# Rotary operands shared out over three engines, and a last layer that starts before the last attention is projected

### Which function is being tuned?

```python
# layer 1: q and one shared kv are projected, rotated and, for kv, normalised per head of 8 features
q = split_heads(x @ Wq.T); kv = split_heads(x @ Wkv.T)
q  = q * cos + rotate_half(q) * sin
kv = kv * cos + rotate_half(kv) * sin
lkv = (kv - mean(kv)) / sqrt(var(kv) + 1e-5) * ln_g + ln_b        # both keys and values
# ... causal softmax attention with q * SCALE, output @ Wo.T + bo
# layer 7
x = x + attention(layernorm(x), w_attn) @ w_proj.T
# layer 8
h = layernorm(x)
scores = softmax(h @ gate_w.T + gate_b); top_v, top_i = top_k(scores, 2)
for e in range(8):
    gate = (top_i == e).sum(-1) * top_v.sum(-1)
    inter = h @ wi.T + bi + (h @ lora_A[e].T) @ lora_B[e].T
    out += gate[..., None] * (relu(inter) @ wo.T + bo)
x = x + out
```

### Which lines change?

The operands of the rotary layer become a function of their own. VectorE keeps the products with cosine and sine, the sum for k, the mean, the centring, the variance, the root's refinement and the scaling of k. GpSimd gets the sum for q, the gain and shift of the values, the rest of q behind its high part, and the lowest parts as before. ScalarE gets the square for the variance; it also applies the gain and shift of k while it reads the turned k from PSUM, and writes both the full-width and the bf16 copy of q and k, four instructions where there were two.

The last attention gets an `Early`: its weights of the last layer are loaded, and batch 0 is projected, normed and turned, between the attention's own instructions. Projection of batch 1, routing by halves of 8 tiles and the last layer's chunks then stand in one stage, `stage_ending`. The class `Lora` holds the same operations as the stages before, by half or by chunk: `logits`, `route_scores` and `route_picks` the routing of one half, `low` one chunk of the low-rank product, `choose` and `multiply` the picked rows, `up_base`, `up_first`, `up_second` and `down` the matmuls of one of a chunk's four hidden blocks. Its chunks are written out where the kernel before had a loop.

```diff
+            def mean_of(c):
+                dve.wait_ge(multiplied.sem, multiplied.at(c + 1))
+                k = features(rotated[:, c % 2, 1, :, :])
+                dve.tensor_tensor(k, half_of(by_cos, c, 1), half_of(by_sin, c, 1), ALU.add).then_inc(k_step.sem, 1)
+                dve.wait_ge(k_step.sem, k_step.at(K_STEPS * c + 1))
+                dve.tensor_reduce(heads(mean), k.rearrange("p j d g -> p j g d"), AX.X, ALU.add).then_inc(k_step.sem, 1)
+                dve.wait_ge(k_step.sem, k_step.at(K_STEPS * c + 2))
...
+                dve.wait_ge(k_step.sem, k_step.at(K_STEPS * c + 3))
+                dve.tensor_tensor(features(k_tok[:, c % 2, :, :]), features(rotated[:, c % 2, 1, :, :]), wide(mean),
+                                  ALU.subtract).then_inc(k_step.sem, 1)
...
+            def variance(c):
+                dve.wait_ge(squared.sem, squared.at(c + 1))
+                dve.tensor_reduce(heads(var), features(square[:, :, :]).rearrange("p j d g -> p j g d"), AX.X,
+                                  ALU.add).then_inc(k_step.sem, 1)
+                dve.wait_ge(k_step.sem, k_step.at(K_STEPS * c + 5))
+                dve.tensor_scalar(shifted[:, :], var[:, :], 1.0 / DH, 1e-5, ALU.mult,
+                                  ALU.add).then_inc(var_step.sem, 1)
...
+                kn = features(k_tok[:, c % 2, :, :])
+                dve.tensor_tensor(kn, kn, wide(rstd), ALU.mult).then_inc(k_normed.sem, 1)
...
+                dve.tensor_tensor(rest[:, 1, :], full[:, c % 2, 1, :], parts[:, c % 2, place(1, 0), :],
+                                  ALU.subtract).then_inc(k_rest_ready.sem, 1)
...
+            multiply(0)
+            mean_of(0)
+            center(0)
             for c in range(CHUNKS):
-                if rotary and c + 1 < CHUNKS:
-                    rotate(c + 1)
-                rest_of(c)
-                if rotary and c + 1 < CHUNKS:
-                    norm_k(c + 1)
-            if rotary:
-
-                var_step.before, root_ready.before, rstd_ready.before = at_start
+                if c + 1 < CHUNKS:
+                    multiply(c + 1)
+                variance(c)
+                if c == 0:
+                    dve.wait_ge(columns_turned.sem, columns_turned.at(2))
+                    dve.tensor_copy(gain_shift[:, :], turned_ps[:, 1, :, 0]).then_inc(columns_ready.sem, 1)
+                else:
+                    rest_of(c - 1)
+                if c + 1 < CHUNKS:
+                    mean_of(c + 1)
+                normalise(c)
+                if c + 1 < CHUNKS:
+                    center(c + 1)
+            rest_of(CHUNKS - 1)
...
+            def square_of(c):
+                act.wait_ge(k_step.sem, k_step.at(K_STEPS * c + 4))
+                if c >= 1:
+                    act.wait_ge(k_step.sem, k_step.at(K_STEPS * c))
+                act.activation(square[:, :, :], k_tok[:, c % 2, :, :], ACT.Square).then_inc(squared.sem, 1)
...
+                q, k = turned_ps[:, c % 2, 0, :], turned_ps[:, c % 2, 1, :]
+                act.mul(full[:, c % 2, 0, :], q, scale)
+                act.mul(parts[:, c % 2, place(0, 0), :], q, scale).then_inc(high_ready.sem, 1)
+                for out in (full[:, c % 2, 1, :], parts[:, c % 2, place(1, 0), :]):
+                    last = act.activation(out, k, ACT.Identity, bias=gain_shift[:, 1:2], scale=gain_shift[:, 0:1])
+                last.then_inc(high_ready.sem, 1)
...
+            def add_q(c):
+                if c >= 2:
+                    pool.wait_ge(turned.sem, turned.at(c - 1))
+                pool.wait_ge(multiplied.sem, multiplied.at(c + 1))
+                pool.tensor_tensor(features(rotated[:, c % 2, 0, :, :]), half_of(by_cos, c, 0), half_of(by_sin, c, 0),
+                                   ALU.add).then_inc(q_added.sem, 1)
+            def values(c):
+                pool.wait_ge(k_normed.sem, k_normed.at(c + 1))
+                if c == 0:
+                    pool.wait_ge(ones_set.sem, ones_set.at(1))
+                else:
+                    pool.wait_ge(v_ready.sem, v_ready.at(c))
+                gain, shift = (field(weights, W_ROT, name)[:, None, :, None].to_broadcast(shape)
+                               for name in ("ln_g", "ln_b"))
+                pool.tensor_tensor(features(gain_v[:, :, :]), features(k_tok[:, c % 2, :, :]), gain,
+                                   ALU.mult).then_inc(gained.sem, 1)
+                pool.wait_ge(gained.sem, gained.at(c + 1))
+                pool.tensor_tensor(v_of_chunk(c).rearrange("p j h d -> p j d h"), features(gain_v[:, :, :]), shift,
+                                   ALU.add).then_inc(v_ready.sem, 1)
...
+            add_q(0)
             for c in range(CHUNKS):
-                if rotary and c + 1 < CHUNKS:
-                    shift(c + 1)
+                if c + 1 < CHUNKS:
+                    add_q(c + 1)
+                values(c)
+                pool.wait_ge(high_ready.sem, high_ready.at(2 * c + 1))
+                if c >= 1:
+                    pool.wait_ge(low_ready.sem, low_ready.at(2 * c))
+                pool.tensor_tensor(rest[:, 0, :], full[:, c % 2, 0, :], parts[:, c % 2, place(0, 0), :],
+                                   ALU.subtract).then_inc(q_rest_ready.sem, 1)
                 for i in range(2):
                     pool.wait_ge(middle_ready.sem, middle_ready.at(2 * c + i + 1))
-                    pool.tensor_tensor(parts[:, c % 2, place(i, 2), :], rest[:, i, :],
-                                       parts[:, c % 2, place(i, 1), :], ALU.subtract).then_inc(low_ready.sem, 1)
+                    pool.tensor_tensor(parts[:, c % 2, place(i, 2), :], rest[:, i, :], parts[:, c % 2, place(i, 1), :],
+                                       ALU.subtract).then_inc(low_ready.sem, 1)
...
+def stage_ending(core, shared, lora, norm, projection, loaded, out):
+    nc = core.nc
+    F, ALL = lora.F, lora.ALL
+    stored = core.counted("x_stored", 16 * CHUNKS)
+    with nc.Block() as block:
+        @block.tensor
+        def _(pe):
+            pe.wait_ge(*loaded)
+            lora.logits(pe, 0)
+            projection.turn(pe, 0)
+            lora.up_base(pe, 0)
+            projection.turn(pe, 1)
+            lora.up_base(pe, 1)
+            lora.low(pe, 0)
+            projection.product(pe, 0)
+            lora.up_base(pe, 2)
+            lora.up_base(pe, 3)
+            projection.product(pe, 1)
+            lora.low(pe, 1)
+            lora.turn_picks(pe, 0)
+            pe.wait_ge(projection.added.sem, projection.added.at(HALVES))
+            lora.choose(pe, 0, 0)
+            lora.choose(pe, 0, 1)
+            lora.up_first(pe, 0)
+            lora.up_first(pe, 1)
+            lora.up_second(pe, 0)
+            for n in range(ALL):
+                c, m = divmod(n, F)
+                if c != 1 and m in (0, 2) and c + 1 < CHUNKS:
+                    lora.choose(pe, c + 1, m // 2)
+                if n + 2 < ALL:
+                    lora.up_first(pe, n + 2)
+                if n == 2:
+                    norm.turn(pe, 3)
+                if n + 1 < ALL:
+                    lora.up_second(pe, n + 1)
+                if n == 5:
+                    lora.turn_picks(pe, 1)
+                lora.down(pe, n)
+                if n == 1:
+                    norm.turn(pe, 2)
+                if n == 2:
+                    lora.logits(pe, 1)
+                if n in (3, 4):
+                    lora.low(pe, n - 1)
+                if n == 5:
+                    lora.choose(pe, 2, 0)
+                    lora.choose(pe, 2, 1)
+        @block.scalar
+        def _(act):
+            act.wait_ge(*loaded)
+            projection.copy(act, 0)
+            projection.copy(act, 1)
+            lora.exp(act, 0)
+            lora.copy_low(act, 0)
+            lora.copy_low(act, 1)
+            lora.copy_picks(act, 0)
+            lora.relu_first(act, 0)
+            lora.relu_first(act, 1)
+            lora.relu_second(act, 0)
+            for n in range(ALL):
+                if n + 2 < ALL:
+                    lora.relu_first(act, n + 2)
+                if n == 2:
+                    norm.copy(act, 3)
+                if n + 1 < ALL:
+                    lora.relu_second(act, n + 1)
+                if n == 1:
+                    norm.copy(act, 2)
+                if n == 3:
+                    lora.exp(act, 1)
+                if n in (3, 4):
+                    lora.copy_low(act, n - 1)
+                if n == 5:
+                    lora.copy_picks(act, 1)
+        @block.vector
+        def _(dve):
+            dve.wait_ge(*loaded)
+            lora.route_scores(dve, 0)
+            lora.route_picks(dve, 0)
+            for half in range(HALVES):
+                projection.add(dve, half)
+            for i in range(2):
+                lora.multiply(dve, 0, i)
+            projection.wait_added(dve)
+            for c in (2, 3):
+                norm.stats(dve, c)
+            for n in range(ALL):
+                c, m = divmod(n, F)
```

(136 more changed lines are left out.)

391 lines of the change are left out of this document (380 added, 11 removed).

### What did one profiled run look like?

The page is one execution under the profiler, slowest core; times in us unless marked ns, Lnnn a source line. Parts: engine busy times, 40 slices in busy tenths (PEclk is TensorE's granted clock), DMA queues, the critical chain, the costliest instruction groups (busy, mean ns, idle before and its releaser), DMA issues. The chain is left out here.

```text
span 1090.9 us, 18267 instructions
## 1 busy us (share of the span) xinstructions
PE 931.0 (85%) x6696; PEld 476.5 (44%) x6696; DVE 702.8 (64%) x1535; ACT 588.6 (54%) x1117; POOL 182.2 (17%) x410
## 2 busy tenths in 40 slices
PE   3416999999989999899999769974799999995998
PEld 2212333333337775556776354542333333323554
DVE  4978899999525645657465553354889999615332
ACT  1221677888766664224766423333368788882232
POOL 0130233222210022301000100003023222220000
PEclk9655799999999999989999869987589999998899
DMA  4023113100011000000000000016111110001000
GB/s 100 24 94 88 32 32 99 50 3 3 1 35 74 1 1 1 0 1 2 1 1 1 1 35 1 0 32 182 41 31 49 31 32 2 3 2 35 1 20 19
DMA packets 22429, 31.58 MB, mean 29 GB/s; under 512 B 5808, under 2 KB 14384, under 8 KB 22064
## 3 DMA queue, kind: packets, MB, share of 16 engines
q1 hardware_dynamic: 22344, 30.46, 9.6%
HBM read 22.71 MB, written 7.34 MB: 28 GB/s over the span
## 5 line engine op out<-in xcount | busy, mean ns | idle before, releaser
L1360 ACT ACTIVATE probs<-score_ps 128x512 f32<-128x512 f32 (+2 forms) x640 | 311.5, 569 | 83.0 <-PE score_ps L1214 80.5
L1287 DVE TENSOR_REDUCE negmax<-side_ps 128x2 f32<-128x1024 f32 (+3 forms) x256 | 286.1, 1169 | 28.3 <-PE side_ps L1179 27.6
L1214 PE MATMUL score_ps<-q_stack,k_stack 54*128 54x512 bf16 (+3 forms) x768 | 166.4, 345 | 6.5 <-ACT probs L1360 3.4
L1237 PE MATMUL sums_ps<-probs,v_tok 128*9 128x512 f32 (+3 forms) x1536 | 161.5, 499 | 1.4 <-ACT sums L1350 1.2
L1179 PE MATMUL side_ps<-k_stack,q_stack 54*128 54x512 bf16 (+3 forms) x768 | 138.3, 368 | 8.4 <-DVE negmax L1287 7.6
L2389 PEld LDWEIGHTS banks<-w_moe,square 128*128 128x128 f32 x768 | 100.4, 191 | 46.5 <-issue 41.4
L2438 DVE SCALAR_TENSOR_TENSOR x<-banks,share,x 128x128 f32<-128x128 f32 x256 | 71.9, 344 | 74.9 <-PE banks L2389 74.1
L1398 POOL TENSOR_SCALAR_AFFINE_SELECT probs<-probs 128x512 f32<-128x512 f32 (+1 forms) x120 | 78.1, 668 | 159.5 <-ACT probs L1360 151.4
L2389 PE MATMUL banks<-w_moe,square 128*128 128x128 f32 x768 | 101.7, 275 | 0.8 <-DVE x L2438 0.4
L2374 PE MATMUL banks<-xT_first,w_moe 128*128 128x512 f32 x192 | 99.7, 604 | 0.0
L1214 PEld LDWEIGHTS score_ps<-q_stack,k_stack 54*128 54x128 bf16 x768 | 54.3, 96 | 90.0 <-ACT probs L1360 68.5
(11 more groups left out here) (243 smaller groups left out, 1211.8 us busy)
## 6 DMA issues: line engine op xcount, KB each, us to landing
parts_rot<-parts SPq DMA_DIRECT2D x4, 768.0 KB, 3.7
q_stack<-rows SPq DMA_DIRECT2D x192, 2.0 KB
parts_ali<-parts SPq DMA_DIRECT2D x4, 768.0 KB, 6.0
w_pair<-w_pair SPq DMA_DIRECT2D x1, 2561.0 KB, 9.2
w_lora<-w_lora SPq DMA_DIRECT2D x2, 906.0 KB, 4.5
w_moe<-w_moe SPq DMA_DIRECT2D x1, 1540.0 KB, 7.1
q_stack<-parts_rot SPq DMA_DIRECT2D x16, 96.0 KB
k_stack<-parts_rot SPq DMA_DIRECT2D x16, 96.0 KB
```

The source lines that it names most:

```text
L1214: last = pe.matmul(score_slot(m)[:, at:at + b - a], k_stack[own(s), first + kt * P:first + (kt + 1) * P], q_stack[own(s), first + a:first ...
L1237: last = pe.matmul(sums_ps[j * SLOT:j * SLOT + DH + 1, a - half * CW:b - half * CW], v_tok[:, g * GROUP + j, kt, :], probs[:, (g * N + i) ...
L1287: last = dve.tensor_reduce(negmax[:, :, pair, first:first + step * (len(segments) - 1) + 1:step], bank[:, :, 0:len(segments) * n_keys * P] ...
L1360: act.activation(probs[:, u % PROBS_RING, j, 0:w], score_slot(m)[:, 0:w], ACT.Exp).then_inc(exp_done.sem, 1)
```

### What were the times without the change?

| what | value |
|---|---|
| time, median of 3 runs | 1094.46 us |
| profiled execution, time and span | 1092.56 us, 1090.9 us |
| busy in the span | TensorE 931.0, VectorE 702.8, ScalarE 588.6, GpSimd 182.2 us |
| rotary operands: first product on VectorE, start of the attention's matmuls | 24.8 us, 83.0 us |
| last attention: last VectorE work, first turn of the projection | 988.5 us, 988.8 us |
| norm before the last layer: first instruction | 998.8 us |
| routing of the last layer: first matmul | 1008.4 us |
| chunks of the last layer on the chain that ended last | from 1023.4 us to 1087.0 us |

### What was predicted before the run?

VectorE was taken to pace the rotary operands and TensorE the last layer's chunks; 6 us saved there plus 16 us at the end, less 4.5 us for early steps, gave 17.5 us off: 1077 us, range 1069 to 1086 us.

### Did it help?

Run time went down by 1.6%.

The changed kernel takes 1077.64 us, the median of four runs (1076.61 to 1078.61), against 1094.97 us before in the runs beside them: a ratio of 0.9841, with a 95% interval from 0.9827 to 0.9854, or 17.3 us off. The profiled execution took 1078.2 us with a span of 1075.6 us; the spans differ by only 15.3 us, mainly since the profiled execution of before, at 1092.56 us, was itself 2.4 us under that median.

The account below looks back on a forecast made before the run.

Parts of the forecast that it names:

- Operands: Rotary operands: VectorE loses 2.7 us a chunk, part comes back; 11.3 us a chunk against 12.4 us, 6 us saved.
- Early steps: Last attention: batch 0's 24 turns and products cost about 4.5 us, as TensorE is already busy 58.12 of 60 us.
- New stage: Behind the last attention: TensorE about 74 us at full clock, 8 us waits, 4 us store; 86 us against 102.
- 8 us of waits: Stage behind the last attention: allowance for waits on the first half's routing, some twenty VectorE steps, and on the second's.
- The way to slower: GpSimd and VectorE exclude each other, early chain delays attention sums, first chunk at half clock: about 1099 us; slower 0.03.
- batch 0's early chain: Last attention: batch 0's early work holds up the attention's last sums, one part of the about 1099 us case.

### Why was the prediction right, and where its terms were off?

The forecast was 1077 us, within 1069 to 1086 us; the kernel took 1077.64 us. The main cause is that the last layer's first chunks now run while the second half of the tokens is normed and routed. Ahead of the chunks stood 34.9 us of projection, norm and routing; now 15.84 us stand there, and the chunks, with that work between their matmuls, are 4.1 us longer. With everything of the change kept, and only the second half's norm and routing put ahead of the first chunk, the kernel took 1.2% or 13 us more than as changed (0.9963 of the time before, against 0.9841): all that the end of the program had gained was gone. The two places of the change add up: with only the end of the program changed the kernel took 0.9911 of the time before, with only the rotary operands changed 0.9939, and the product is 0.9850.

- **Operands.** Said: VectorE sets the pace; it loses 2.7 us of work a chunk, gets part back because GpSimd's work holds it up, and takes 11.3 us a chunk in place of 12.4 us; 6 us saved, which the attention gets whole. Measured: 11.03 us for that chunk, attention 6.7 us earlier, and with the operands alone 0.9939 of the time before (0.9919 to 0.9959), which holds those 6.7 us. The 12.4 us was one interval only; the next one of the kernel before was 13.1 us. The hold-up is real: with GpSimd's gain and shift of the values left out, VectorE's centring of k went from 1.55 to 0.69 us and a chunk from 11.03 to 10.17 us. The Trainium skill (SBUF — State Buffer, section "SBUF: two separate sides") says that a VectorE operation with two SBUF inputs and a GpSimd operation that reads SBUF take a shared pair of ports for the whole instruction, and that the later one waits. By that rule the centring, started 0.06 us behind GpSimd's 1.06 us gain, would wait about 1 us; the trace agrees to 0.14 us, with 0.86 us more.
- **Early steps.** Said: 24 turns and products of batch 0 cost about 4.5 us in an attention whose TensorE is full. Measured: 26.39 us against 22.33 us for that stretch at the same clock, 4.1 us. By themselves they bring nothing that could be told: with the early steps but the old order of norm, routing and chunks, all tokens normed again, the kernel took 0.9946 of the time before, against 0.9939 with the operands alone. What they give is that half of the tokens can be routed as soon as the attention ends.
- **New stage.** Said: about 74 us of TensorE at full clock, a figure given without its working, 8 us of waits and 4 us for the store, 86 us in place of 102. Measured: 87.5 us in place of 102.4. The two terms were mis-sized in opposite directions. TensorE was busy 79.6 us (12.58 us ahead of the chunks and 67.05 us over them), at a granted clock of 0.89 in the first part and 0.97 in the second; by these shares about 3.8 us of it, an estimate (0.11 x 15.84 + 0.03 x 67.72), is clock that was not granted. It stood still for 3.9 us, less than half of the 8 us. The last stretch was the 3.9 us of before.
- **What the sum left out.** The stretch of the attention that follows the early steps took 11.79 us at a granted clock of 0.71, against 9.28 us at 1.00 before: 2.5 us that no term had. It need not come from the early steps, since the same stretch took 11.46 us at 0.70 in a kernel without them. In the spans the sum is -6.9 + 4.1 + 2.5 - 14.9 = -15.2 us, against the -15.3 us read from them; the medians differ by 17.3 us. So it is in part luck that forecast and time lie 0.6 us apart: the forecast's terms together promised 2.2 us more than the spans show, and the medians differ by 2.0 us more than the spans.
- **The way to slower.** The prediction feared three things together. The first was that GpSimd and VectorE exclude each other and a chunk of the operands takes 14 us; they did hold each other up, but at 11.03 us a chunk. The second was that batch 0's early chain delays the last sums of the attention; it was through at 960.2 us, ahead of the next copy of these sums at 965.5 us. The third was that TensorE works the new stage's first chunk at half clock; it did so for 3.7 us only, from 1003.98 to 1007.70 us at a granted clock of 0.54, and over all chunks the clock was 0.97.

### What carries over to other kernels?

When a stage must wait for a decision over all tokens, such as a routing, cut the decision by halves and let the first half's matmuls run over the second half's chain: here that alone was worth 13 us, while starting half of the projection early, without it, was worth nothing that could be told, as its steps only moved into an engine that was full. Price a move between VectorE and GpSimd by which of the other's operations run at that time: of 2.7 us of VectorE work taken away per chunk, about 1.7 us remained as a gain (6.7 us over four chunks). And compare equal stretches at equal granted clock before a difference is charged to new work.

### What was not expected of the hardware?

The same 58 matmuls near the end of the last attention, in the same order, took 9.28 us at a granted clock of 1.00 in the kernel before and 11.46 us at 0.70 in the kernel with the operands alone, neither of which has early steps. With early steps ahead of them they took 10.47 to 10.63 us at 0.84 in three kernels, 11.50 us at 0.70 in one, and 11.79 us at 0.71 in the changed one. In the changed kernel the clock was at half for five microseconds in which TensorE never stood still (behind the length in us stand the busy us of TensorE, its weight loads, VectorE, ScalarE and GpSimd, then the granted clock, the DMA share and GB/s):

```profile
970.00:975.00 5.00, 5.00 (x23) 0.53 (x22) 0.00 (x0) 2.97 (x6) 1.25 (x3) 0.50 0.00 0
```

Just ahead of it TensorE had waited four times for VectorE and ScalarE, 0.29, 0.25, 0.21 and 0.21 us, and it waited as often and as long at the same matmuls in the kernel before, where the clock stayed at 1.00. So the clock of that stretch follows neither from the early steps nor from these waits. Each kernel was profiled in one execution, and what decides the clock was not tried.
